# The begin of a graph-attention-expert program on one core: another order of loads, constants, statistics and idle products

## The diff under test

The first tile of x is the first load of SyncE's queue, and the edges follow it. Biases, the vector VEC and SELB move from ScalarE's queue to SyncE's, behind the third tile; Q and P weights move behind the last tile. TensorE multiplies a block of ones by itself 18 times as soon as GpSimd has filled it, before its first step. ScalarE computes one root on a spare cell at once. Half of the clearing of AT goes from GpSimd to VectorE. In the list the float16 counting row ("iota") becomes a step behind the first tile's statistics, the preparation of the edges is cut in two, statistics of tiles 3 to 9 come later, the second and third tile are normalized at other places, and the adjacency groups begin 1.4 planned units later and end where they did.

```diff
--- before.py
+++ after.py
@@ -25,6 +25,7 @@
 SPREAD = 15
 BATCH = [(0, 1), (1, 3), (3, 6), (6, 10)]
 ROOTS = 2
+STATS_AT = (8.3, 9.3, 9.5, 17.0, 18.5, 20.0, 30.0, 31.5, 33.0, 34.5)
 NEWTON = 14
 NB, LEAD = 8, 6
 AHEAD = 4
@@ -33,6 +34,7 @@
 NEXP = 64
 CAP = 156
 FILL = 9
+WARM = 18
 NEAR = 8
 
 
@@ -78,24 +80,25 @@
 
     begin, pair, unit, turn = 12.0, 6.0, 2.7, 1.5
     spent = 0
-    at(11.2, "prep", 0)
+    for t, step in ((9.2, "iota"), (9.6, "prep"), (10.5, "prep2")):
+        at(t, step, 0)
     at(50.0, "prep", 1)
     work = [m * (33 + w) + 2 * (16 + w) for _, m, w in GRP]
     for g, w in enumerate(work):
-        t = 13.6 + 96 * spent / sum(work)
+        t = 15.0 + 94.6 * spent / sum(work)
         spent += w
         at(t - 2.3, "oh", g)
         at(t, "atm", g)
         at(t + 0.8, "ata", g)
-    for i in range(NT):
-        at(8.3 + 1.7 * i, "st", i)
+    for i, t in enumerate(STATS_AT):
+        at(t, "st", i)
     for q, (a, b) in enumerate(BATCH):
-        at(8.3 + 1.7 * (b - 1) + 0.5, "sq" if q < ROOTS else "nwt", q)
-        at(8.3 + 1.7 * (b - 1) + (0.9 if q < ROOTS else 5.0), "rr", q)
+        at(STATS_AT[b - 1] + 0.1, "sq" if q < ROOTS else "nwt", q)
+        at(STATS_AT[b - 1] + (0.2, 0.6, 4.5, 4.5)[q], "rr", q)
     for i in range(NT):
         k = begin + pair * i
-        xt = k - (3.0 if i else 1.5)
-        at(xt - 1.2, "xn", i)
+        xt = k - (1.5, 2.5, 3.0)[min(i, 2)]
+        at(xt - 1.2 - 2.0 * (i == 1), "xn", i)
         at(xt, "xt", i)
         at(xt + 1, "xtc", i)
         for q in range(4):
@@ -538,6 +541,10 @@
                 if use > 1:
                     pe.wait_ge(moved[b], use - 1)
                 return b, use
+
+            pe.wait_ge(s_pool, 1)
+            for q in range(WARM):
+                mm(PS[:, 7, 0:128], KVB[:, 0, :], KVB[:, 0, :], start=True, stop=True)
 
             for step in order:
                 kind = step[0]
@@ -765,7 +772,7 @@
                 for q in range(n):
                     mm(PS[:, b, 0:257], HPX[:, 0, 0:128], HPX[:, 1, :], start=True, stop=True)
 
-            pe.wait_ge(s_pool, 3)
+            pe.wait_ge(s_pool, 4)
             b, use = bank("near")
             idle(b, 4)
             pe.wait_ge(s_ohs, 2)
@@ -883,19 +890,22 @@
                 dve.wait_ge(s_link, done[0])
 
             KBIi, SMIi = KBI.bitcast(I32), ORD.bitcast(I32)
-            dve.wait_ge(sd_cst, 16)
-            V.tensor_copy(IOTA16[:, 0:288], IOTA)
-            V.tensor_scalar(IOTA16[:, 288:NT * WMAX], IOTA[:, 0:NT * WMAX - 288], 288.0, None, ALU.add).then_inc(s_oh, 1)
-            dve.wait_ge(s_pool, 1)
+            V.memset(big(AT0 + 3125, 3125).bitcast(F16), 0.0)
+            dve.wait_ge(s_pool, 3)
 
             for step in order:
                 kind = step[0]
-                if kind == "prep" and step[1] == 0:
+                if kind == "iota":
+                    dve.wait_ge(sd_cst, 16)
+                    V.tensor_copy(IOTA16[:, 0:288], IOTA)
+                    V.tensor_scalar(IOTA16[:, 288:NT * WMAX], IOTA[:, 0:NT * WMAX - 288], 288.0, None, ALU.add).then_inc(s_oh, 1)
+                elif kind == "prep" and step[1] == 0:
                     dve.wait_ge(sd_edg, 48)
                     V.tensor_scalar(KBIi, SRCC, 7, None, ALU.arith_shift_right)
                     V.tensor_tensor(REL, DSTC, CHK[:, 1, :], ALU.subtract)
                     link(V.tensor_scalar(SMIi, SRCC, 127, None, ALU.bitwise_and))
                     link(V.tensor_copy(SMF, SMIi))
+                elif kind == "prep2":
                     V.tensor_scalar(NSM, SMF, -1.0, None, ALU.mult)
                     link(V.tensor_copy(KBI, KBIi))
                     link(V.tensor_tensor(KBI, KBI, WCOL, ALU.mult))
@@ -978,7 +988,7 @@
                         bp, up = at_of(("at", g - 1))
                         dve.wait_ge(moved[bp], up)
                     else:
-                        dve.wait_ge(s_pool, 2)
+                        dve.wait_ge(s_pool, 4)
                     dve.wait_ge(full[b], use)
                     win = AT16[:, :, bass.ds(first, w)]
                     V.tensor_tensor(win, PS[:, b, 0:NT * w].rearrange("p (b w) -> p b w", b=NT), win,
@@ -1317,20 +1327,14 @@
         def scalar(act):
             act.dma_start(CST[:, :], cst_in[:, 0:723]).then_inc(sd_cst, 16)
             act.dma_start(WK, wqkvp[0].rearrange("(k p) n -> p k n", p=128)).then_inc(sd_w["k"], 16)
-            act.dma_start(VEC[:, :], vec_in[:, :]).then_inc(sd_vec, 16)
-            act.dma_start(BK, brow_in[:, 0:512]).then_inc(sd_brow, 16)
-            act.dma_start(BP, brow_in[:, 512:1024]).then_inc(sd_brow, 16)
-            act.dma_start(SELB, cst_in[:, 723:851]).then_inc(sd_brow, 16)
-            act.dma_start(WQ, wqkvp[2].rearrange("(k p) n -> p k n", p=128)).then_inc(sd_w["q"], 16)
-            act.dma_start(WP, wqkvp[3].rearrange("(k p) n -> p k n", p=128)).then_inc(sd_w["p"], 16)
+            act.wait_ge(s_pool, 2)
+            A.activation(EST[:, 3:4], EPS[:, 0:1], ACT.Sqrt)
 
             for step in order:
                 kind = step[0]
                 if kind == "sq":
                     q = slice(*BATCH[step[1]])
                     act.wait_ge(s_st, BATCH[step[1]][1])
-                    if step[1] == 0:
-                        act.wait_ge(s_pool, 2)
                     A.activation(RR[:, q], MV[:, q, 1], ACT.Sqrt, bias=EPS[:, 0:1]).then_inc(s_sq, 1)
                 elif kind == "xn":
                     i, n = step[1], rows(step[1])
@@ -1367,6 +1371,8 @@
                 elif kind == "kexp":
                     i, n, (b, use) = step[1], rows(step[1]), at_of(("k", step[1]))
                     u, w = PHI[i % 4][0:n, :], TMP[0:n, 2 * (i % 2) + 1, :]
+                    if i == 0:
+                        act.wait_ge(s_pool, 4)
                     act.wait_ge(moved[b], use)
                     if i >= 2:
                         act.wait_ge(s_phi, i - 1)
@@ -1516,13 +1522,13 @@
             act.wait_ge(sd_out, 16 * NT)
 
         def gpsimd(pool):
+            G.memset(KVB[:, 0, :], 1.0).then_inc(s_pool, 1)
+            G.memset(EPS[:, :], 1e-5).then_inc(s_pool, 1)
             G.memset(MV[:, :, :], 1.0).then_inc(s_pool, 1)
-            G.memset(big(AT0, 6250), 0.0)
             G.memset(NEG1[:, :], -1.0)
             G.memset(NWV[:, 2, :], 1.5)
-            G.memset(EPS[:, :], 1e-5).then_inc(s_pool, 1)
+            G.memset(big(AT0, 3125), 0.0)
             G.memset(ONEB[:, :], 1.0).then_inc(s_pool, 1)
-            G.memset(KVB[:, 0, :], 1.0).then_inc(s_pool, 1)
             for step in order:
                 kind = step[0]
                 if kind == "phi":
@@ -1628,15 +1634,22 @@
                 landing = sd_half if e >= 62 and h == 0 else sd_we[e // 2 % NPR]
                 sp.dma_start(weights(e, 1024 * h, 1024), we_in[e][:, 1024 * h:1024 * h + 1024]).then_inc(landing, 16)
 
-            sp.dma_start(EDG[:, :, :], edg_in.rearrange("p (a t) -> p a t", a=2)).then_inc(sd_edg, 16)
-            sp.dma_start(WCOL, wcol_in[:, :]).then_inc(sd_edg, 16)
-            sp.dma_start(CHK[:, 0:2, :], chk_in.rearrange("p (a t) -> p a t", a=2)).then_inc(sd_edg, 16)
             for i in range(NT):
                 n = rows(i)
                 sp.dma_start(XA[0:n, i, :], x_in[128 * i:128 * i + n, :]).then_inc(sd_row[i], 16)
-                if i == 2:
+                if i == 0:
+                    sp.dma_start(EDG[:, :, :], edg_in.rearrange("p (a t) -> p a t", a=2)).then_inc(sd_edg, 16)
+                    sp.dma_start(WCOL, wcol_in[:, :]).then_inc(sd_edg, 16)
+                    sp.dma_start(CHK[:, 0:2, :], chk_in.rearrange("p (a t) -> p a t", a=2)).then_inc(sd_edg, 16)
+                elif i == 2:
+                    sp.dma_start(BK, brow_in[:, 0:512]).then_inc(sd_brow, 16)
+                    sp.dma_start(BP, brow_in[:, 512:1024]).then_inc(sd_brow, 16)
+                    sp.dma_start(SELB, cst_in[:, 723:851]).then_inc(sd_brow, 16)
                     sp.dma_start(LOROW[:, :], low_in[:, 0:NG]).then_inc(sd_edg, 16)
                     sp.dma_start(FRWi, low_in[:, NG:NG + ET]).then_inc(sd_edg, 16)
+                    sp.dma_start(VEC[:, :], vec_in[:, :]).then_inc(sd_vec, 16)
+            sp.dma_start(WQ, wqkvp[2].rearrange("(k p) n -> p k n", p=128)).then_inc(sd_w["q"], 16)
+            sp.dma_start(WP, wqkvp[3].rearrange("(k p) n -> p k n", p=128)).then_inc(sd_w["p"], 16)
             sp.wait_ge(s_q, 12)
             sp.dma_start(WV, wqkvp[1].rearrange("(k p) n -> p k n", p=128)).then_inc(sd_w["v"], 16)
             sp.wait_ge(s_key, NKEY["flag"])
```

## The computation

```python
# x 1250 x 512, src and dst 20000 edges; heads H = 8, D = 64
xn = layernorm(x)
# graph network: aggregate, two products with batch norm over the nodes
h = (1 + eps) * xn + segment_sum(xn[src], dst, 1250)
h = relu(batch_norm(h @ W1 + b1, g1, be1))          # W1 512 x 1024
h = relu(batch_norm(h @ W2 + b2, g2, be2))          # W2 1024 x 512
gnn = xn + h
# linear attention
q, k, v = elu(xn @ Wq + bq) + 1, elu(xn @ Wk + bk) + 1, xn @ Wv + bv
kv = einsum("shd,she->hde", k, v)
z = 1 / einsum("shd,hd->sh", q, k.sum(0))
mix = einsum("shd,hde,sh->she", q, kv, z) @ Wp + bp
x = x + gnn + mix
# experts: four hashes, the best two choose an expert each, capacity 156
out = x + mean over 2 of gelu(layernorm(x)[sel] @ We1[e]) @ We2[e]    # 64 experts
```

## Where the time went without the edit

| | before |
|---|---|
| median of three executions | 557.75 us |
| the profiled execution | 558.88 us, span 557.1 us |
| PE busy | 524.2 us (94%) |
| DVE busy | 348.0 us (62%) |
| ACT busy | 253.1 us (45%) |
| POOL busy | 92.7 us (17%) |
| the chain that ended last | PE 77%, DMA 8%, DVE 7%, issue 5% |

### One profiled run, no edit

The page is one execution under the profiler, slowest core; times in us unless marked ns, Lnnn a source line. Parts: engine busy times, 40 slices in busy tenths (PEclk is TensorE's granted clock), DMA queues, the critical chain, the costliest instruction groups (busy, mean ns, idle before and its releaser), DMA issues.

```text
span 557.1 us, 8514 instructions
## 1 busy us (share of the span) xinstructions
PE 524.2 (94%) x2810; PEld 362.6 (65%) x2810; DVE 348.0 (62%) x981; ACT 253.1 (45%) x554; POOL 92.7 (17%) x119
## 2 busy tenths in 40 slices
PE   0799999999998999999999999997999999999997
PEld 0344444455488888899999999985555554545545
DVE  4888787767876545638888234388344445344767
ACT  2787766676544533125665222347333334333300
POOL 4141101100000000000000000003144444445310
PEclk9999999999999999999999999999799999999999
DMA  8500000000020006465007322987999999999978
GB/s 301 209 2 1 1 1 1 1 1 0 2 77 0 1 0 214 166 237 207 2 0 281 136 75 77 349 348 278 338 406 416 414 415 412 413 416 415 400 267 310
DMA packets 32409, 105.69 MB, mean 190 GB/s; under 512 B 4640, under 2 KB 10017, under 8 KB 25324
## 3 DMA queue, kind: packets, MB, share of 16 engines
q1 hardware_dynamic: 22364, 86.09, 39.8%
q0 software_dynamic: 4880, 9.78, 4.7%
q10 hardware_dynamic: 5120, 9.25, 4.7%
HBM read 93.48 MB, written 17.84 MB: 200 GB/s over the span
## 4 chain that ended last, share of the span: by engine, by line
PE 77%; DMA 8%; DVE 7%; issue 5%; POOL 1%; DVEq 1%; ACT 1%; SPq 0%; POOLq 0%; ACTq 0%
PE PS L533 8%; PE PS L532 8%; PE PS L534 8%; PE PS L834 7%; PE PS L848 6%; PE PS L607 6%; DMA BIG<-xx_rows,TIDX 6%; PE PS L570 5%; PE PS L562 5%; PE PS L636 4%; PE PS L637 4%; PE PS L753 3%; PE PS L596 3%; PE PS L824 2%; DMA KSUM<-xx_rows,TIDX 2%
## 5 line engine op out<-in xcount | busy, mean ns | idle before, releaser
L532 PE MATMUL PS<-ROUND 128*128 128x416 f32 (+3 forms) x232 | 83.8, 361 | 0.0
L533 PE MATMUL PS<-ROUND 128*128 128x416 f32 (+3 forms) x232 | 83.5, 360 | 0.0
L534 PE MATMUL PS<-ROUND 128*128 128x416 f32 (+3 forms) x232 | 83.4, 359 | 0.0
L848 PE MATMUL PS<-BIG 128*64 128x512 f32 x208 | 52.8, 592 | 0.2 <-DVE BIG L1271 0.2
L1085 DVE BATCH_NORM_STATS2 BST<-BIG 128x6 f32<-128x416 f32 (+1 forms) x36 | 20.7, 590 | 44.0 <-ACT BIG L1448 35.5
L636 PE MATMUL PS<-ROUND 128*128 128x416 f32 (+3 forms) x120 | 43.5, 363 | 2.3 <-DVE ROUND L1002 1.8
L984 DVE TENSOR_TENSOR BIG<-PS,BIG 128x280 f32 (+17 forms) x69 | 30.7, 445 | 23.4 <-PE PS L596 19.4
L532 PEld LDWEIGHTS PS<-ROUND 128*128 128x128 f32 (+1 forms) x232 | 43.6, 188 | 2.6
L534 PEld LDWEIGHTS PS<-ROUND 128*128 128x128 f32 (+1 forms) x232 | 43.6, 188 | 2.5
L533 PEld LDWEIGHTS PS<-ROUND 128*128 128x128 f32 (+1 forms) x232 | 43.5, 188 | 2.4
L965 DVE TENSOR_SCALAR BIG<-BIG 128x180 f16<-128x180 f16 (+20 forms) x157 | 43.1, 321 | 0.0
(11 more groups left out here) (271 smaller groups left out, 967.5 us busy)
## 6 DMA issues: line engine op xcount, KB each, us to landing
BIG<-in_we SPq DMA_DIRECT2D x46, 1024.0 KB
BIG<-in_we SPq DMA_DIRECT2D x12, 512.0 KB
y_rows<-KVB SPq DMA_DIRECT2D x19, 256.0 KB
BIG<-y_rows SPq DMA_DIRECT2D x9, 512.0 KB, 9.2
EXTRA<-in_we SPq DMA_DIRECT2D x4, 1024.0 KB
XA<-in_we SPq DMA_DIRECT2D x4, 1024.0 KB
BIG<-in_wqkvp ACTq DMA_DIRECT2D x3, 1024.0 KB, 15.0
XA<-in_we SPq DMA_DIRECT2D x6, 512.0 KB
```

The lines of the kernel that those rows point to most:

```text
L532: mm(o, ah, bh, start=first, stop=False)
L533: mm(o, ah, bl, start=False, stop=False)
L534: return mm(o, al, bh, start=False, stop=last)
L848: ins = mm(PS[64 * j:64 * j + 64, b, :], HT[:, s, 128 * f2 + 64 * j:128 * f2 + 64 * j + 64], weights(2 * r + j, 1024 + 512 * f2, 512), sta ...
```

## Measured

Faster: a run takes 0.51% less time than it did.

The changed kernel took 555.10 us (median of 22 executions, 552.14 to 559.14), the kernel before 558.28 us (median of 22, 555.00 to 561.52). The ratio is 0.9949, 95% interval 0.9928 to 0.9970: 3.2 us were gained by the medians and 2.8 by the ratio, where 5.7 had been forecast.

What follows compares the result with a forecast made beforehand. The prediction took the first tile's chain to bound the opening and TensorE the rest of the front from about 30 us; 4.0 + 1.0 + 0.7 = 5.7 us gained gave 552.0 us, range 548.5 to 556.0.

Steps and rivals of the forecast that it cites:

- The first product at 9.5 to 10.5, 4.0 us of gain: Opening: x's first tile loaded first, statistics near 5 us, first real products at 9.5 to 10.5 instead of 14.00; 4.0 us gained.
- Whatever lets TensorE begin earlier shifts everything behind it: From about 30 us to the front's end TensorE sets the pace; no later wait would swallow a few microseconds of gain.
- Idle products save 1.0 us: Opening: idle products from about 1 us quicken the first real products; 2.0 us at full pace, 1.0 counted.
- Late statistics save 0.7 us: Between 20 and 25 us: moving six statistics behind the first one-hots relieves VectorE, for which TensorE stood 2.07 us; 0.7 gained.

## Afterwards

### Why the forecast gain was almost twice the measured one

**The main cause.** The gain was 3.2 us, not 5.7, because TensorE got its first real work late and at half clock. In the changed kernel the transposes of the first tile ended at 7.71 us; the copy that frees the products stood on ScalarE behind the root of tiles 2 and 3, which waits for their statistics, and ran at 11.63; TensorE stood 4.55 us, the granted clock fell to 0.50, and the first tile's products (four, which the trace shows as eight passes) took 6.48 us where 3.67 is their time at full clock. The second tile waits for their end, since its copy stands on ScalarE behind the exponential of the first tile's K result: its products began 3.41 us after it in the changed kernel, and 3.41 or 3.42 us after it in three variants with the same order on ScalarE (42 idle products, none, early statistics). Both halves had to be mended together to show it, at the mark by which the variants are compared, the first product of the aggregation (one profiled execution each). With the copy ahead of the root and idle products in TensorE's gaps it came at 104.27 us, 1.87 us earlier than in the changed kernel (106.14; before 109.53), and the program took 551.72 us, ratio to before 0.9902 (0.9871 to 0.9932). With the copy alone moved it came at 106.58 and nothing was gained on the changed kernel.

**"The first product at 9.5 to 10.5, 4.0 us of gain": the step that failed first.** The inputs of this term were right: statistics at 4.39 us where about 5 were forecast, K weights landed by 8.9. What was left out is the order on ScalarE: the sum followed the first tile's own chain and forgot that another tile's instruction stands between two links of it. The change itself had put it there, and the diff shows it: the planned time of that root went from 8.3 + 3.4 + 0.5 = 12.2 to 9.5 + 0.1 = 9.6, ahead of the copy, which stayed at 12.0 - 1.5 + 1 = 11.5. The first product came at 12.26, a gain of 1.74 in place of 4.0. The Trainium skill (page "Perfetto Trace Analysis", section "Tensor Engine Instruction (MATMUL, LD_WEIGHTS)") calls the execution queues of ScalarE, VectorE and GpSimd strictly first in, first out; the trace agrees, with a ready copy that waits 3.9 us on an engine which does nothing for 4.50.

**"Whatever lets TensorE begin earlier shifts everything behind it": wrong as put.** With the copy first the products began at 9.05, 4.95 us before the old 14.00, and the aggregation was only 2.95 us earlier than the old one. TensorE had then run ahead of its supply: it stood 2.28, 1.45 and 2.04 us for codes, the sum into AT and the second tile's copy, and the clock at 0.50 made 4.06 us of work 6.70. A first product is not the pace-setter of an opening; the end of the pauses is. The second half of the claim, that nothing later swallows a gain, held in the changed kernel: 3.39 us at the aggregation, 3.08 us at 353 us, 3.2 us in the medians. It did not hold everywhere: in three of the eight profiled executions the granted clock fell behind a pause near 165 us, and the way from the aggregation to the logits took 247.8 to 248.2 us, in the other five 246.3 to 246.6. With the new loads and the old order of the list, 1.62 us gained at the aggregation had become 0.08 us there.

**"Idle products save 1.0 us": no.** They ended at 6.8 us, and the pause behind them undid them. Without them the aggregation began at 105.94, 0.20 us earlier than with them. 42 idle products in place of 18, long enough to bridge the pause, did work, even though they put off the first real product by 2.18 us: passes of 3.70 us instead of 6.48, aggregation 0.59 us earlier than in the changed kernel. The Trainium skill (page "TensorE: Matmul & The Clock Gate", Part 1: The HAM clock gate) says that the array runs at half rate by default and that activity releases it; the traces agree, 0.81 us a pass behind the pause against 0.46 without it.

**"Late statistics save 0.7 us": half of it.** With the old times of the statistics of tiles 4 to 10 the aggregation began at 105.48, earlier and not later. The first tile's products happened to end 0.99 us earlier in that execution, because the clock came back sooner, and 0.66 of it arrived; so about 0.33 us speak for the late statistics. Two readings under this term were off. The list moves seven statistics, not six. And of the 2.07 us that TensorE stood between 20 and 25 us only 1.09 ended with VectorE; the other 0.98 ended with the second tile's normalization on ScalarE. Timeline of the kernel before:

```profile
21.08 0.66 PE L551 MATMUL PS<-CST,BIG 128*128 128x128 f32 x4 [0.98 <-ACT BIG L1338]
...
22.98 0.35 PE L596 MATMUL PS<-BIG 128*128 128x100 f16 x4 [1.09 <-DVE BIG L984]
```

**What the sum left out.** The new order of the list was worth more than the forecast gave it. Of the 3.39 us at the aggregation only 1.02 were gained up to the second tile's products (23.17 before, 22.15 after). The other 2.37 were gained behind them: from there to the aggregation it took 86.36 us before and 83.99 in the changed kernel. With the new loads and the old list it took 86.38 us, and the aggregation came at 107.91, so loads, clearing, early root and idle products brought 1.62 us and the list 1.77. With the old list TensorE starts early too (9.20) and pauses again, 2.24 us of it for the second tile's normalization, which stands behind codes on ScalarE; the granted clock was 0.61 from 20 to 26 us, and from the second tile's products to the first tile's product with its K result it took 6.24 us where the changed kernel takes 4.06. How the 1.77 us divide between that clock and the single moved steps was not tried, beyond the 0.33 us of the statistics.

So 5.7 was not what this order of instructions gives. With both faults mended the aggregation came 5.26 us before the old one, near the forecast, but that nearness is partly luck: the first product was then 4.86 us earlier (9.14 against 14.00), where 4.0 were forecast, only 2.89 of that arrived at the second tile's products (20.28 against 23.17), and the other 2.37 came from behind them, where the sum had put 0.7.

### What to carry to other kernels

When a load is brought forward, walk every engine on the way of its tile in that engine's own order, and ask of each instruction ahead of it whose data it waits for; a forecast along the tile's dependencies alone is an upper bound. Idle products are worth what the real work that follows them without a pause gains: put them into the pauses in front of real products, or leave them out. And where an earlier start makes pauses longer, price the clock in the work behind them: with the first copy moved ahead and the pauses left empty it cost 2.64 us, more than the 1.99 us by which the second tile's products came earlier.

### What the runs showed of the hardware that was not expected

Being busy again did not bring the clock back at once: with the first tile's copy ahead of the root and no idle products in the gaps, TensorE worked without a pause from 20.16 us, and its four passes at 22.36 still took 3.53 us (0.88 each, against 0.49 at full clock).

The granted clock reads 1.00 in the opening of the kernel without idle products and of the kernel before, although their first passes took 6.30 us for eight and 4.94 for six; where no idle products had run first, the durations tell the clock and that column does not.

A pause much later cost the clock in some executions and not in others. TensorE stands 1.78 us between 162 and 166 us in the changed kernel and in the one with the copy first and the gaps filled; in the profiled execution of the first the clock stayed, in that of the second it fell for some microseconds, first line the stretch of the pause and second the one behind it (columns: length, PE busy, clock, DMA share, GB/s):

```profile
162.00:166.00 4.00, 2.22 (x14) 1.00 0.00 0
166.00:170.00 4.00, 4.00 (x23) 1.00 0.00 0
```

```profile
162.00:166.00 4.00, 2.22 (x10) 0.85 0.02 4
166.00:170.00 4.00, 4.00 (x17) 0.72 0.00 0
```

The aggregation had begun 1.87 us earlier in the second; at the logits 0.32 us of that were left (352.41 against 352.73). Two more of the eight profiled executions show such a fall there, those with early statistics (0.57 from 166 to 170 us) and with the old list (0.75). One execution of each kernel was profiled, so whether the kernel or chance decides is not shown. But the clock varies between executions of one kernel: of the changed kernel's 22 the fastest, 552.14 us, had a mean granted clock of 0.995, and the slowest, 559.14 us, 0.981. Such falls are one reason why single executions of one kernel spread over several microseconds, 4 to 8 where ten or more were taken.
